# Transformer block: keys placed sooner, one weight loaded later, another order of the work between the loop and the feed-forward part, and a last group finished on two engines

### What is the reference?

```python
def attn(x):                                  # x (8, 256, 128)
    q, k, v = split_heads(x @ w_qkv.T + b_qkv)   # 16 heads of 8
    s = q @ k.T / sqrt(8) + where(abs(i - j) <= 8, 0, -inf)
    return merge(softmax(s) @ v) @ w_out.T + b_out
W1 = einsum('k,kir,kro->io', softmax(top_k(fc1_logits)), fc1_A, fc1_B)   # (128, 512), all 32 pairs
W2 = einsum('k,kir,kro->io', softmax(top_k(fc2_logits)), fc2_A, fc2_B)   # (512, 128), all 32 pairs
x = layernorm(x + attn(x))
x = layernorm(x + gelu_tanh(x @ W1) @ W2)
```

### Which lines change?

`late` (output weight, identity, output bias) is issued on SyncE's queue between the third batch's input and the third chunk, and no longer on ScalarE's queue at the start. The mask matmuls of the scores are issued ahead of the wait for the keys. ScalarE places the keys straight behind the queries, ahead of the exponential. Behind the loop TensorE and ScalarE do the same pieces in another order. In the last group GpSimd adds epsilon for the first two steps, ScalarE applies the norm to tiles 0 and 1 and stores them from its own queue, and VectorE and SyncE do tiles 2 and 3.

```diff
 # SyncE
             load_xT(2)
+            sp.dma_start(late_sb[:, :], late).then_inc(late_loaded, 16)
             load_chunk(2)
...
-            for tiles in LAST:
+            for tiles in LAST[1:]:
                 a, e = tiles[0], tiles[-1] + 1
-                sp.wait_ge(yo_made, GT * (g - 1) + e)
+                sp.wait_ge(yo_made, GT * (g - 1) + e - len(LAST[0]))
 # TensorE, scores(b)
                 if b == 0:
                     pe.wait_ge(masks_made, 4)
+                    pe.wait_ge(q0_placed, NQ)
                     pe.wait_ge(kx_cleared, 1)
                 else:
                     pe.wait_ge(shifted, 2 * b)
-                pe.wait_ge(qk_placed, (NQ + 1) * (b + 1))
-                if b == 0:
-                    pe.wait_ge(q0_placed, NQ)
                 for j in range(NQ):
                     r = slice(QB * j, QB * (j + 1))
                     pe.matmul(s_ps[:, j, :], pick_bf[r, :], band_bf[r, :, :], start=True, stop=False,
                               skip_group_check=True)
+                pe.wait_ge(qk_placed, (NQ + 1) * (b + 1))
 # TensorE, behind the loop
             ff_in(0, 0)
             ff_in(0, 1)
             ff_in(0, 2)
+            ff_in(0, 3)
             attend(b, 0)
             project_out(b - 1)
-            ff_in(0, 3)
-            ff_in(1, 0)
             attend(b, 1)
             turn_x1(b - 2)
             pe.wait_ge(w2t_copied, 1)
             for i in range(FI):
                 mm = pe.transpose(w2_ps[:, i * D:(i + 1) * D], w2t[:, i * P:(i + 1) * P], ident[:, :])
             mm.then_inc(w2_ready, 1)
+            ff_in(1, 0)
             ff_in(1, 1)
             project_out(b)
             pe.wait_ge(w2_copied, 1)
 # ScalarE
             act.dma_start(xT[:, 0, HALO:HALO + S], xt[:, 0, :]).then_inc(xT_loaded[0], 16)
-            act.dma_start(late_sb[:, :], late).then_inc(late_loaded, 16)
...
                 if b + 2 < B:
                     place_q(b + 2)
-                if b == -1:
-                    place_k(1)
+                    place_k(b + 2)
                 exponentials(b + 1, 0)
-                if 0 <= b < B - 2:
-                    place_k(b + 2)
...
             gelu(0, 3)
-            copy_x1T(B - 3)
             act.wait_ge(w2_ready, 1)
             act.activation(w2[:, :, :].rearrange("p i d -> p (i d)"), w2_ps, ACT.Copy).then_inc(w2_copied, 1)
+            copy_x1T(B - 3)
             copy_x1T(B - 2)
...
+            g = GROUPS - 1
+            n = g % 2
+            tiles = LAST[0]
+            a, e = tiles[0], tiles[-1] + 1
+            act.wait_ge(stored[n], 16 * (g // 2))
+            for t in tiles:
+                act.wait_ge(mv2_made, GT * g + t + 1)
+                act.activation(neg_mean[:, t:t + 1], mv2[:, n, t, 0:1], ACT.Copy, scale=-1.0).then_inc(mean_negated, 1)
+            act.wait_ge(rstd2_made, g + 1)
+            for t in tiles:
+                act.wait_ge(mean_negated, t + 1)
+                act.activation(shift2[:, t:t + 1], neg_mean[:, t:t + 1], ACT.Identity,
+                               scale=rstd2[:, n, t:t + 1]).then_inc(shift2_made, 1)
+            for t in tiles:
+                act.wait_ge(shift2_made, t + 1)
+                act.activation(yo[:, n, t, :], zz[:, n, t, :], ACT.Identity, bias=shift2[:, t:t + 1],
+                               scale=rstd2[:, n, t:t + 1]).then_inc(yo_last, 1)
+            act.wait_ge(yo_last, len(tiles))
+            act.dma_start(out_v[:, g * GT + a:g * GT + e, :], yo[:, n, a:e, :]).then_inc(stored[n], 16)
 # VectorE, last group
-                add_eps(g, tiles[0], tiles[-1] + 1)
+                if tiles[-1] == GT - 1:
+                    add_eps(g, tiles[0], tiles[-1] + 1)
             dve.wait_ge(stored[g % 2], 16 * (g // 2))
             for k, tiles in enumerate(LAST):
-                dve.wait_ge(rstd2_made, g + k + 1)
-                for t in tiles:
-                    scale_tile(g, t)
+                if k > 0:
+                    dve.wait_ge(rstd2_made, g + k + 1)
+                    for t in tiles:
+                        scale_tile(g, t)
 # GpSimd, last group
-            for k, tiles in enumerate(LAST):
-                pool.wait_ge(var2_eps, g + k + 1)
+            n = g % 2
+            for k, tiles in enumerate(LAST[:-1]):
+                c = slice(tiles[0], tiles[-1] + 1)
+                pool.wait_ge(mv2_made, GT * g + tiles[-1] + 1)
+                pool.tensor_tensor(veps2[:, n, c], mv2[:, n, c, 1], epsc[:, c], ALU.add).then_inc(last_eps, 1)
+                pool.wait_ge(last_eps, k + 1)
                 power(g, tiles[0], tiles[-1] + 1)
+            pool.wait_ge(var2_eps, g + 1)
+            power(g, GT - 1, GT)
```

More of the change, by code:

```diff
@@ L131, in block_kernel @@
         rstd2 = sb("rstd2", [P, 2, GT])
+        neg_mean = sb("neg_mean", [P, GT])
+        shift2 = sb("shift2", [P, GT])
         yo = sb("yo", [P, 2, GT, D])
@@ L243, in block_kernel @@
         var2_eps = sem("var2_eps")
+        last_eps = sem("last_eps")
         rstd2_made = sem("rstd2_made")
         yo_made = sem("yo_made")
+        mean_negated = sem("mean_negated")
+        shift2_made = sem("shift2_made")
+        yo_last = sem("yo_last")
         yo_centred = sem("yo_centred")
```

### What does the profiler show before the change?

One profiled execution on the slowest core, in us unless ns is written; L12 is line 12 of the kernel. 1 busy time (PEld: TensorE's weight loads), 2 busy tenths in 40 slices (PEclk: granted clock), 3 DMA queues, 4 the chain that ended last, 5 costly groups with the idle time before them and its releaser, 6 DMA issues.

```text
span 113.5 us, 4053 instructions
## 1 busy us (share of the span) xinstructions
PE 106.2 (94%) x1674; PEld 77.3 (68%) x1674; DVE 85.8 (76%) x203; ACT 74.5 (66%) x138; POOL 61.9 (55%) x100
## 2 busy tenths in 40 slices
PE   5999999999999999899999999999989999999930
PEld 2677574586576478478558747768758999898920
DVE  2395999939997998996999699999547277537491
ACT  4179957839599889897989789448973180806200
POOL 8862263232499599569939939922551721301960
PEclk9999999999999999999999999999999999999997
DMA  2899989876897897970000000000000000220033
GB/s 70 263 309 355 303 258 308 247 263 196 237 318 217 270 286 211 313 255 9 0 6 0 6 0 0 6 0 6 0 6 0 0 3 28 70 79 14 0 92 92
DMA packets 10673, 14.46 MB, mean 127 GB/s; under 512 B 1056, under 2 KB 6560, under 8 KB 10656
## 3 DMA queue, kind: packets, MB, share of 16 engines
q1 hardware_dynamic: 10368, 13.88, 39.0%
q10 hardware_dynamic: 288, 0.33, 0.8%
HBM read 13.16 MB, written 1.05 MB: 125 GB/s over the span
## 4 chain that ended last, share of the span: by engine, by line
PE 43%; DMA 25%; DVE 12%; ACT 12%; issue 4%; POOL 1%; POOLq 1%; ACTq 0%
DMA parts<-in_weights 22%; PE ps L442 9%; ACT vx L571 5%; PE ps L356 5%; PE ps L381 3%; PE ps L424 3%; DVE top L695 3%; DMA xT<-in_x_t 3%; PE ps L435 3%; PE ps L436 2%; PE ps L437 2%; PE ps L403 2%; PE ps L416 2%; PE ps L393 2%; PE ps L337 2%
## 5 line engine op out<-in xcount | busy, mean ns | idle before, releaser
L424 PE MATMUL ps<-parts 128*128 128x512 f32 x44 | 23.2, 623 | 0.0
L571 ACT ACTIVATE vx<-v_sb 32x512 f32<-32x512 f32 x32 | 21.3, 665 | 1.8 <-DVE v_sb L658 1.1
L695 DVE TENSOR_REDUCE top<-ps 128x16 f32<-128x768 f32 x16 | 15.2, 947 | 6.3 <-PE ps L356 6.3
L862 POOL TENSOR_TENSOR widl<-parts,widh 128x512 fp32r<-128x512 f32 x10 | 12.9, 1286 | 8.3 <-ACT widh L586 8.3
L558 ACT ACTIVATE qx<-ps,bqm,small_sb 128x256 f32<-128x256 f32 x28 | 13.5, 564 | 4.9 <-PE ps L356 4.7
L855 POOL TENSOR_TENSOR parts<-parts,wcol 128x256 f32<-128x256 f32 x16 | 9.6, 616 | 12.4 <-DMA parts<-in_weights 11.2
L697 DVE TENSOR_TENSOR pr<-ps,top 128x768 f32<-128x768 f32 x16 | 15.3, 957 | 0.6
L381 PEld LDWEIGHTS ps<-vx,pT 128*32 128x32 f32 x768 | 9.7, 111 | 8.8 <-issue 8.5
L578 ACT ACTIVATE pr<-pr 128x768 f32<-128x768 f32 x16 | 13.4, 842 | 3.2 <-DVE pr L697 3.2
L356 PEld LDWEIGHTS ps<-kx,qx 32*128 32x128 f32 x512 | 15.4, 187 | 0.0
L703 DVE STREAM_TRANSPOSE pT<-pr 128x768 f32<-128x768 f32 x16 | 15.0, 942 | 0.2 <-ACT pr L578 0.2
(11 more groups left out here) (94 smaller groups left out, 188.1 us busy)
## 6 DMA issues: line engine op xcount, KB each, us to landing
parts<-in_weights SPq DMA_DIRECT2D x32, 320.0 KB, 4.1
xr<-in_x SPq DMA_DIRECT2D x8, 128.0 KB, 3.8
xT<-in_x_t SPq DMA_DIRECT2D x7, 128.0 KB, 4.6
out<-yo SPq DMA_DIRECT2D x3, 256.0 KB, 2.3
v_masks_sb<-in_v_masks SPq DMA_DIRECT2D x1, 200.0 KB, 3.5
late_sb<-in_late ACTq DMA_DIRECT2D x1, 192.0 KB, 3.5
xT<-in_x_t ACTq DMA_DIRECT2D x1, 128.0 KB, 3.2
wqkT<-in_w_qk_t SPq DMA_DIRECT2D x1, 128.0 KB, 3.1
```

The source lines that it names most:

```text
L424: mm = pe.matmul(w_ps, parts[:, c % RING, 0:D], parts[:, c % RING, D:], start=start, stop=stop, skip_group_check=True)
L571: act.activation(vx[r, b % 2, :, :, :, u, 0:HD].rearrange("p i w j d -> p (i w) j d"), v_sb[r, :, :].rearrange("p m (j d) -> p m j d", j=N ...
L695: dve.tensor_reduce(t3, s4, AX.X, ALU.max).then_inc(max_found, 1)
L862: pool.tensor_tensor(widl[:, n, :], parts[:, c % RING, D:], widh[:, n, :], ALU.subtract).then_inc(wide_low, 1)
```

### What were the times without the change?

| | before |
|---|---|
| time, median of 3 runs | 116.05 us |
| the profiled execution: its time, its span | 115.32 us, 113.5 us |
| granted TensorE clock, mean | 0.993 of full |
| TensorE matmul busy | 106.2 us (94%) |
| VectorE busy | 85.8 us (76%) |
| ScalarE busy | 74.5 us (66%) |
| GpSimd busy | 61.9 us (55%) |
| chain that ended last | PE 43%, DMA 25%, DVE 12%, ACT 12%, issue 4% |

### What happened to the run time?

Faster: a run takes 3.1% less time than it did.

The changed kernel took 112.27 us (median of 4 runs, 111.92 to 112.81); the kernel before took 115.88 us (median of 4 runs) beside it. The ratio is 0.9687, 95% interval 0.9639 to 0.9736, so about 3.6 us less. The prediction was 113.8 us with a range of 112.7 to 114.9: the right side, but too little.

What follows compares the result with a forecast made beforehand. It saw no single bound: TensorE and VectorE nearly tied in the loop, weight stream just behind, then TensorE alone to about 107 us. 0.6 + 1.2 + 0.4 = 2.2 us off 116.05 us gave 113.8 us, range 112.7 to 114.9.

Steps and rivals of the forecast that it cites:

- The loop was put at 0.6 us: Batch loop: placing keys first removes TensorE's transpose waits, but VectorE takes this up only where it waits; 0.6 us gained.
- little later: Batch loop: TensorE's removed key wait gives about 0.35 us at 38 us, 0.35 at 47.5 us, little in later rounds.
- the cap: Batch loop: VectorE can take up TensorE's gain only where it waits for scores, 0.84 us at 63.5 us.
- the exponential, 0.37 us later, costs nothing: Batch loop: the exponential comes 0.37 us later, but VectorE's transposes that need it start over 2 us behind it.
- Behind the loop 1.2 us were forecast: End of the loop: new order fills TensorE's waits with independent work; 1.2 us of idle time gained, reaching the end.
- its three terms, 0.27, 0.74 and 0.2 us: End of the loop: TensorE idle times filled during waits for the first gelu and the values, about 1.2 us together.
- The tail was put at 0.4 us: Tail: VectorE loses two small additions and the last store no longer queues behind two others on SyncE; 0.4 us gained.
- its larger term: Tail: VectorE loses two small additions of 0.17 and 0.15 us ahead of the last tile's moments.
- some 0.1 us was left for it: Tail: last store no longer queues behind two others on SyncE, three issues taking 1.38 us; no size of its own given.
- For the late load nothing was counted: Start: late load leaves the first transfers and joins the weight stream, same bytes; nothing counted, 0.3 us either way.
- The feared case: Late load delays chunks or misses the row bias at 13.3 us, stopping TensorE's queue; 116.7 us, slower given 0.04.

### Why was the prediction too small?

The time fell from 115.88 to 112.27 us, and the main cause is one line moved on ScalarE: the keys are placed ahead of an exponential, so TensorE no longer waits for them in four rounds of the loop. In the traces the loop (from the second batch's scores to the first feed-forward matmul) fell from 64.22 to 62.81 us, 1.41 of the 3.40 us of span; done alone, the move took 1.4 us off the kernel (114.17 against 115.55 us, ratio 0.9868, 0.9838 to 0.9899). The new order of TensorE's and ScalarE's work behind the loop is 1.24 us, the new tail 0.59 us. Every kernel with the keys first has a loop of 62.74 to 62.81 us, and every one with them behind 64.20 us or more, whatever else it has. The mask matmuls issued ahead of the wait for the keys gave nothing that shows: with the keys first the loop takes 62.78 us without them and 62.81 us with them, with the keys behind 64.22 and 64.20 us.

**The loop was put at 0.6 us; it gave 1.41 us. This is the step that failed.** The prediction expected TensorE's waits for the keys to go, which was right, and mis-sized what they are worth. It failed in two places.

The first, and by far the larger, is how the waits were priced. The prediction counted 0.35 us at each of two waits and "little later" for the others. But one TensorE stream overlaps each group of matmuls with the next (in the second fence below the group that starts at 45.89 is shown until 47.01 us, and the next starts at 46.85), and a wait breaks the overlap as well. The kernel before at the clearest of these waits, and the same place in the kernel after:

```profile
46.33 1.13 PE L424 MATMUL ps<-parts 128*128 128x512 f32 x2
47.80 0.41 PE L403 MATMUL ps<-late_sb,x 128*128 128x128 f32 x2 [0.35 <-issue]
48.05 0.81 PE L337 MATMUL ps<-xT,v_masks_sb 128*128 128x384 f32 x2
```
```profile
45.89 1.12 PE L432 MATMUL ps<-parts 128*128 128x512 f32 x2
46.85 0.38 PE L411 MATMUL ps<-late_sb,x 128*128 128x128 f32 x2
47.07 0.81 PE L345 MATMUL ps<-xT,v_masks_sb 128*128 128x384 f32 x2
```

From the compose step to the values it is 1.72 us before and 1.18 us after: the wait costs 0.54 us where 0.35 us is shown as idle. The other 0.19 us is lost overlap. The Trainium skill says in "TensorE: Matmul & The Clock Gate", section "Single matmul latency", that a lone bf16 matmul at the full clock takes a constant of about 166 ns over the time of its columns. The 0.19 us here is near that, at a mean granted clock of 0.993, but these matmuls are on f32 data, and no run here shows that it is the same constant. The four waits cost 0.30, 0.54, 0.32 and 0.32 us by these starts, 1.48 us in all, and show 0.09, 0.35, 0.13 and 0.13 us of idle time, so each costs 0.19 to 0.21 us more than it shows. The first had been put at 0.35 us, near its cost; the second at its idle time alone; the last two, 0.64 us together, were passed over as little.

The second is the cap. The prediction held that VectorE could take up only what it waits for scores, and read one such wait, 0.84 us. As that is more than the 0.70 us it had counted at TensorE, the cap can have taken no more than the last 0.1 us off. But it was read too low: the timeline of before had two more such waits in the rounds concerned:

```profile
44.29 0.96 DVE L695 TENSOR_REDUCE top<-ps 128x16 f32<-128x768 f32 x1 [0.25 <-PE ps L356]
...
53.99 0.96 DVE L695 TENSOR_REDUCE top<-ps 128x16 f32<-128x768 f32 x1 [1.07 <-PE ps L356]
```

With 0.25, 1.07 and 0.84 us, 2.16 us in all, VectorE was no limit in these rounds; in the kernel after none, 0.54 and 0.54 us are left, so in the first of the three it has no room shown any more. TensorE's scores begin 9.45, 9.70, 9.47 and 8.62 us apart before, and 9.18, 9.18, 9.18 and 8.30 us after: TensorE sets all four.

**That the exponential, 0.37 us later, costs nothing was right.** With the keys first, alone or with the rest, the loop shortens by 1.44 and 1.41 us where TensorE's waits were worth 1.48 us, and in the rounds from 16 us on no transpose on VectorE waits for an exponential, before or after.

**Behind the loop 1.2 us were forecast and 1.24 us came.** The prediction called its three terms, 0.27, 0.74 and 0.2 us, idle time. But ahead of the matmul that waits for the first gelu the trace shows 0.53 us idle, while by the starts that wait cost 0.70 us (82.23 to 83.16 us, where two such matmuls are 0.23 us apart in the kernel after, 82.60 to 82.83). So this sum, unlike the loop's, held the lost overlap, and its size came out. That the gain reaches the end since TensorE is busy without a break from there was right: the tail stage is the same with either order, to 0.07 us. That 1.24 us fits so closely is in part luck: with the old order put back into the changed kernel the stage took 1.48 us longer. With the keys sooner TensorE waits longer for the values in the old order (0.39 us; with the keys moved alone 0.37 us, and the stage takes 26.96 us instead of 26.74), so the old order loses again some 0.2 us of what the keys give, and the two parts are worth that much more together than one by one.

**The tail was put at 0.4 us and gave 0.59 us; its larger term came out by another way.** Put back alone, the old tail made this stage 0.56 us longer. The prediction counted the two small additions that VectorE loses at their durations, 0.17 + 0.15 = 0.32 us, and VectorE's scaling of the last tile does start 0.34 us sooner, counted from the first matmul of the last tiles (110.79 - 104.92 = 5.87 us before, 107.64 - 102.11 = 5.53 us after). But VectorE's own list gained only 0.15 us: its last addition of epsilon starts 4.85 us behind that matmul before and 4.70 us after (109.77 and 106.81 us). Before, its next instruction started 0.08 us behind the start of the first of the two additions, not 0.17:

```profile
107.90 0.17 DVE L745 TENSOR_SCALAR veps<-mv 128x2 f32<-128x2 f32 x1
107.98 0.28 DVE L816 TENSOR_TENSOR zz<-ps,x 128x128 f32<-128x128 f32 x1
```

The other 0.19 us come between that last addition and the scaling, 1.02 us before and 0.83 us after, where GpSimd's last power lies. Before, it waited for VectorE; now it runs straight behind the power ahead of it, and the scaling waits for it. Before, and after:

```profile
110.00 0.75 POOL L912 TENSOR_TENSOR rstd<-veps,halfc 128x1 f32<-128x1 f32 x1 [0.38 <-DVE veps L745]
```
```profile
106.41 1.19 POOL L939 TENSOR_TENSOR rstd<-veps,halfc 128x1 f32<-128x1 f32 x2
107.64 0.35 DVE L794 TENSOR_SCALAR yo<-zz,mv,rstd 128x128 f32<-128x128 f32 x1 [0.23 <-POOL rstd L939]
```

All eight traces have these distances, 4.85 and 1.02 us with the old tail and 4.70 and 0.83 us with the new, to 0.01 us. So 0.32 us was a lucky figure for 0.34. From the scaling to the end it is 2.71 us before and 2.46 us after, 0.25 us where some 0.1 us was left for it: the last of three stores on SyncE queued behind two others, and now one of the three is issued by ScalarE. SyncE's last issue ends 1.07 us behind the start of the scaling before and 0.72 us after, so the issue is done some 0.35 us sooner and what is left to the end is some 0.1 us longer; no run tries the two by themselves.

**For the late load nothing was counted, and nothing can be measured.** The first scores begin at 7.02 instead of 7.99 us, but the second pair of chunks comes no sooner, and TensorE then waits for it where it did not before:

```profile
12.35 1.12 PE L432 MATMUL ps<-parts 128*128 128x512 f32 x2 [0.67 <-POOL parts L882]
```

So 0.97 us are down to 0.16 us at the second batch's scores, and that start lies between 13.80 and 14.75 us over eight traces with the load in either place. With it put back alone the ratio is 0.9710 (0.9667 to 0.9753) against 0.9687 (0.9639 to 0.9736), which tells nothing. The Trainium skill states in "DMA: Bandwidth & Descriptors", section "Issuing engines are not separate DMA queues", that transfers run on the same 16 DMA engines whichever engine issues them, so the queue alone gives only issue time; the bytes ahead of the second pair of chunks are the same in both kernels, and the traces do not speak against it: the pair was scaled at 11.42 us before and at 11.68 us after, and over all eight traces at 11.11 to 12.37 us with the load at the start and 11.68 to 12.63 us with the later load. The feared case, TensorE held up by the row bias, did not occur: its matmul runs at 13.31 us, at its turn.

**Undoing the keys cost more than doing them gave.** With the keys alone put back behind the exponential the kernel took 114.31 us, 2.0 us over the changed kernel's 112.27. In the execution that was profiled (114.75 us) the loop took 65.10 us, 0.9 us over the kernel before: a pair of chunks came late, by 0.96 us counted from the second batch's scores, ScalarE placed the keys 0.84 us late, and TensorE lost 1.09 us there instead of 0.30. Two of the other three executions took 113.85 and 113.88 us, and the gap is about the size of this loss, but they have no trace. No trace with the keys first has the pair as late by that count (16.32 us behind the second batch's scores, against 15.42 us at most), so it is not shown that the new order takes such a lateness off the path. What the traces show is some room: in the kernel after the keys end 0.59 us ahead of the transposes (37.08 against 37.67 us), in the kernel before 0.05 us ahead (38.03 against 38.08 us). How often a late landing falls on the old order, and whether the late load's place has a share in it, is not settled.

### What carries over to other kernels?

When TensorE is the engine that sets a round, price a wait by the distance between the starts of the matmuls before and behind it, and compare with a round where the wait is absent; the idle time alone misses the lost overlap, and small waits in many rounds add up. Price a small instruction that goes in the same way: two additions of 0.17 and 0.15 us were worth 0.15 us together. Before a gain is capped by a second engine, read all of that engine's waits in the rounds concerned, not the longest line one happens to see. What another engine waits for, above all when it frees a shared buffer, belongs ahead of work that has room, in the list of the engine that does both.

### What did the runs show of the hardware?

The start of the kernel is not steady: up to the second batch's scores eight traces of near-identical work took 13.80 to 14.75 us, and the pair of chunks around 29 us was scaled from 27.73 to 30.63 us, a spread of 2.9 us (2.5 us counted from the second batch's scores). The stages that TensorE sets, by contrast, repeat to 0.07 us (62.74 to 62.81 us in the loop of five kernels with the keys first, 25.50 to 25.52 us behind the loop in five with the new order). A stage read in the trace therefore tells parts of a change apart that the total time, with intervals of half a per cent, does not.
